# First two bodies of a software pipeline: normalisation, every other difference and the q/k evacuations on VectorE, the q/k norms behind the angles

### What is the reference?

```python
q = _l2norm(to_heads(q))
k = _l2norm(to_heads(k))
cos = jnp.einsum('bhsd,bhtd->bhst', q, k)
g_dist = jnp.arccos(jnp.clip(cos, -1.0 + EPS, 1.0 - EPS)) * SPHERE_RADIUS
attn_score = (1.0 + g_dist / BANDWIDTH ** 0.5) ** (-D_INTRINSIC - ALPHA)
...
h = h + _L0_attn_ref(_layernorm(h, axis=-1), L0_attn_w_qkv, L0_attn_b_qkv, L0_attn_w_out, L0_attn_b_out)
h = h + _L0_ffn_ref(_layernorm(h, axis=-1), L0_ffn_w_gate, L0_ffn_w_up, L0_ffn_w_down)
```

### What does the change do?

In body -2 VectorE normalises x1 of group 0, and already there takes the moments of group 1 and normalises it; ScalarE computes the second group's reciprocal deviation between its q/k evacuations. In body -1 VectorE takes the differences of the odd samples (GpSimd keeps the even ones), and evacuates q and k with their squares. ScalarE goes from its logarithms straight to the angles, and computes the inverse norms of group 1 behind them, once the logarithm table is back. TensorE's products with these norms wait accordingly. From body 0 on, the order of work is the one of before.

```diff
@@ -897,7 +898,8 @@
             def difference(g, s):
 
                 pool.wait_ge(ln_ready, g * G + s + 1)
-                pool.tensor_tensor(sc[0:S, s, :], lnp[0:S, s % 2, :], sc[0:S, s, :], ALU.subtract).then_inc(x_ready, 1)
+                pool.tensor_tensor(sc[0:S, s, :], lnp[0:S, s % 2, :], sc[0:S, s, :], ALU.subtract
+                                   ).then_inc(x_ready, 1 if g else 2)
...
@@ -932,7 +934,7 @@
                                        ALU.subtract, ALU.mult).then_inc(x1_ready, 1)
 
             def body(it, before, now):
-                out_, score, proj = 0 in now, 1 in now, 2 in now
+                out_, score, proj = 0 in now, 1 in now, 0 in now and 2 in now
...
@@ -944,15 +946,17 @@
                     normalise1(it + 2, range(3, NR))
                 if out_:
                     scale_values(it, 2)
-                if score:
+                if score and not out_:
+                    for s in range(0, G, 2):
+                        difference(it + 1, s)
+                if score and out_:
                     difference(it + 1, 0)
                 if out_:
                     scale_values(it, 3)
-                if score:
+                if score and out_:
                     for s in range(1, G - 1):
                         difference(it + 1, s)
-                    if out_:
-                        pool.wait_ge(x2_ready, (it + 1) * NR)
+                    pool.wait_ge(x2_ready, (it + 1) * NR)
                     difference(it + 1, G - 1)
                 for u in range(4 if 2 in now else 0):
...
@@ -983,8 +987,12 @@
             def logs(it, s):
 
                 act.wait_ge(clip_ready, it * 2 * G + 2 * s + 2)
-                if s >= 2:
+                if s >= 2 and it:
                     act.wait_ge(x_ready, it * G + s - 1)
+                elif s >= 2 and s % 2:
+                    act.wait_ge(first_odd_ready, s // 2)
+                elif s >= 2:
+                    act.wait_ge(x_ready, s)
                 act.activation(lnp[0:S, s % 2, :], sc[0:S, s, :], ACT.Ln, bias=1.0)
                 act.activation(sc[0:S, s, :], sc[0:S, s, :], ACT.Ln, bias=1.0, scale=-1.0).then_inc(ln_ready, 1)
...
@@ -1016,6 +1024,8 @@
 
                 if step == "tanh":
                     act.wait_ge(x_ready, g * G + 2 * k + 2)
+                    if g == 0:
+                        act.wait_ge(first_odd_ready, k + 1)
...
@@ -1062,7 +1072,7 @@
                         out_turned(it, (s - 5) // 2)
                     if 0 in now and s not in OUT_ON_DVE:
                         weighted_out(it, s)
-                    if s == 0 and 2 in now and it < 0:
+                    if s == 0 and now == {2}:
...
@@ -1079,13 +1089,16 @@
                     logs(it + 1, n)
                 if 0 in now and 2 not in now:
                     rstd(rstd2, mv2, mv2_ready, it, rstd2_ready, rstd_order(it, 2))
-                for u in range(8 if 2 in now else 0):
+                late_norms = 1 in now and 0 not in now
+                for u in range(8 if 2 in now and not late_norms else 0):
                     qk_raw(it + 2, u)
                     if u == 1 and 0 in now:
                         rstd(rstd2, mv2, mv2_ready, it, rstd2_ready, rstd_order(it, 2))
                     if u == 4:
                         qk_norm(it + 2, 0)
-                if 2 in now:
+                    if u == 5 and now == {2}:
+                        rstd(rstd1, mv1, mv1_ready, it + 3, rstd1_ready, rstd_order(it + 1, 1))
+                if 2 in now and not late_norms:
                     qk_norm(it + 2, 1)
...
@@ -1096,6 +1109,9 @@
                         angle(it + 1, *ANGLES_AT[u])
                 if 1 in now:
                     act.preload_act_table_set(LN_EXP)
+                    if late_norms:
+                        for k in range(2):
+                            qk_norm(it + 2, k)
                     if it + 3 < NG:
                         rstd(rstd1, mv1, mv1_ready, it + 3, rstd1_ready, rstd_order(it + 1, 1))
                     for k, step in POWERS:
@@ -1172,6 +1188,27 @@
                 dve.scalar_tensor_tensor(out=dst, in0=bank(u % 4, HALF), scalar=1e12,
                                          in1=dst, op0=ALU.min, op1=ALU.mult).then_inc(unit_ready, 1)
 
+            def first_difference(s):
+
+                dve.wait_ge(ln_ready, s + 1)
+                dve.tensor_tensor(sc[0:S, s, :], lnp[0:S, s % 2, :], sc[0:S, s, :], ALU.subtract
+                                  ).then_inc(first_odd_ready, 1)
+
+            def qk_raw(g, u):
+
+                f, hf = UNIT_OF[u]
+                raw = unit_place(u, qT, kT)
+                dve.wait_ge(qk_done, g * 8 + u + 1)
+                dve.tensor_scalar(raw, bank(4 + NUMBER["qk", u] % 4, HALF), w.q_bias[:, f:f + 1], None, ALU.add
+                                  ).then_inc(raw_ready, 1)
+                if u >= 4:
+                    dve.wait_ge(n2_done, g * 2 + 1)
+                dve.wait_ge(raw_ready, g * 8 + u + 1)
+                dve.tensor_tensor(sq[:, u % 4, :], raw, raw, ALU.mult).then_inc(sq_ready, 1)
+
+            def normalise1(g):
+                normalise(x1, h_in, mv1, rstd1, mv1_ready, rstd1_ready, g, x1_ready)
...
@@ -1242,14 +1279,18 @@
                     key_mass(it, 0)
                 for t in (2, 3) if down else ():
                     result(it - 1, t)
-                if proj:
-                    if not out_:
-                        moments1(it + 2)
+                first = now == {2}
+                second = score and proj and not out_
+                if first:
+                    moments1(it + 2)
+                    normalise1(it + 2)
                 for s in range(G):
                     if out_ and s in OUT_ON_DVE:
                         weighted_out(it, s)
                     if score:
                         clip(it + 1, s)
+                        if second and s and s % 2 == 0:
+                            first_difference(s - 1)
...
@@ -1262,8 +1303,15 @@
                     head_out(it, G - 1)
                     for t in range(NR):
                         residual(it, t, before)
+                if second:
+                    first_difference(G - 1)
                 if proj:
                     turned(x1T, x1T_lo, "x1T", x1_tr, x1_high, x1T_ready, it + 2)
+                if second:
+                    for u in range(8):
+                        qk_raw(it + 2, u)
+                if first or second:
+                    moments1(it + 3)
                 if out_:
...
@@ -1275,8 +1323,10 @@
                 for u in range(UNITS):
                     if out_:
                         mlp_unit(it, u)
-                    if u == MOMENTS1_AT and 2 <= it + 3 < NG:
+                    if u == MOMENTS1_AT and out_ and it + 3 < NG:
                         moments1(it + 3)
+                    if u == 0 and first:
+                        normalise1(it + 3)
                     for n in K_AT.get(u, ()) if proj else ():
...
@@ -1349,7 +1399,7 @@
             def head_sums(it, k, now):
 
                 g = it + 2
-                if k:
+                if k and g != 1:
...
@@ -1361,7 +1411,9 @@
             def norms_back(it, k):
 
                 g = it + 2
-                pe.wait_ge(inv_ready, g * 2 + k + 1)
+                pe.wait_ge(inv_ready, g * 2 + (2 if g == 1 else k + 1))
+                if g == 1 and k:
+                    pe.wait_ge(unit_ready, g * 8 + 4)
...
@@ -1469,9 +1521,12 @@
                         qk_proj(it, u, before, now)
                         if u == 4:
                             head_sums(it, 0, now)
-                    norms_back(it, 0)
+                    if it + 2 != 1:
+                        norms_back(it, 0)
                     qk_proj(it, 7, before, now)
                     head_sums(it, 1, now)
+                    if it + 2 == 1:
+                        norms_back(it, 0)
```

More of the change, by code:

```diff
@@ L749, in transformer @@
         ln_ready, x_ready = sem("ln_ready"), sem("x_ready")
+        first_odd_ready = sem("first_odd_ready")
         tanh_ready, atan_ready = sem("tanh_ready"), sem("atan_ready")
```

### Where does the old version spend its time?

One profiled execution on the slowest core, in us unless ns is written; L12 is line 12 of the kernel. 1 busy time (PEld: TensorE's weight loads), 2 busy tenths in 40 slices (PEclk: granted clock), 3 DMA queues, 4 the chain that ended last, 5 costly groups with the idle time before them and its releaser, 6 DMA issues.

```text
span 1001.0 us, 17710 instructions
## 1 busy us (share of the span) xinstructions
PE 787.9 (79%) x7154; PEld 654.0 (65%) x7154; DVE 627.0 (63%) x1369; ACT 644.6 (64%) x690; POOL 495.9 (50%) x433
## 2 busy tenths in 40 slices
PE   4978562665188988898989788979888898979788
PEld 3854221453167776687768677867777687868587
DVE  0555633264297578657865975697579658866652
ACT  0212130369968896789778868977896789779220
POOL 3033323487166556646754575475556643744021
PEclk9989665768569999999999999999998999889879
DMA  9830001201001100100010011000000000010000
GB/s 301 290 109 1 0 11 34 63 1 32 0 2 32 33 2 28 41 24 1 28 64 1 29 32 33 1 29 33 33 1 29 32 2 1 28 33 1 28 1 28
DMA packets 23314, 36.89 MB, mean 37 GB/s; under 512 B 1425, under 2 KB 20497, under 8 KB 23105
## 3 DMA queue, kind: packets, MB, share of 16 engines
q1 hardware_dynamic: 21344, 29.40, 8.8%
q0 software_dynamic: 1888, 6.36, 2.0%
HBM read 30.05 MB, written 10.75 MB: 41 GB/s over the span
## 4 chain that ended last, share of the span: by engine, by line
PE 38%; DVE 23%; ACT 14%; issue 4%; POOL 3%; DVEq 1%; DMA 0%; SPq 0%; POOLq 0%; ACTq 0%
PE ps L1381 11%; DVE key_mass L1197 6%; PE ps L1442 4%; DVE scores L1163 4%; PE ps L1297 4%; PE ps L1399 4%; PE ps L1316 3%; PE ps L1422 3%; DVE stats L1111 3%; ACT scores L1019 3%; ACT scores L1022 3%; PE ps L1412 3%; PE ps L1345 2%; ACT scores L1040 2%; ACT scores L1037 2%
## 5 line engine op out<-in xcount | busy, mean ns | idle before, releaser
L900 POOL TENSOR_TENSOR scores<-ln_one_plus_cos,scores 82x1312 f32<-82x1312 f32 x64 | 190.4, 2986 | 64.7 <-DVE h_in L1148 42.4
L1197 DVE TENSOR_REDUCE key_mass<-scores 82x16 f32<-82x1312 f32 x64 | 94.9, 1482 | 32.5 <-ACT scores L1040 32.5
L893 POOL TENSOR_TENSOR v_weighted<-v_weighted 82x256 f32<-82x256 f32 x64 | 39.1, 611 | 142.2 <-DVE v_weighted L1200 142.1
L1163 DVE TENSOR_SCALAR scores<-ps 82x1312 f32<-82x1312 f32 x64 | 96.4, 1506 | 18.4 <-PE ps L1316 18.3
L1381 PE MATMUL ps<-x2T,w_gate_up 128*128 128x328 f32 x384 | 94.7, 328 | 15.3 <-DVE oT L1179 11.4
L1179 DVE TENSOR_TENSOR oT<-ps,oT 128x328 f32<-128x328 f32 x96 | 47.6, 496 | 88.2 <-ACT oT L1031 87.4
L1316 PE MATMUL ps<-qT,kT 32*82 32x164 f32 x1024 | 60.3, 356 | 45.1 <-DVE scores L1163 43.1
L1381 PE MATMUL ps<-x2T_lo,w_gate_up 128*128 128x328 f32 x384 | 90.6, 318 | 5.6 <-DVE x2T_lo L1141 5.6
L915 POOL CAST hidden_high<-oT 128x328 fp32r<-128x328 f32 x64 | 29.3, 457 | 127.7 <-DVE oT L1183 127.7
L1381 PE MATMUL ps<-x2T,w_gate_up_lo 128*128 128x328 f32 x384 | 90.4, 316 | 0.0
L988 ACT ACTIVATE ln_one_plus_cos<-scores 82x1312 f32<-82x1312 f32 x64 | 82.4, 1287 | 7.8 <-POOL scores L900 6.2
(11 more groups left out here) (200 smaller groups left out, 2060.1 us busy)
## 6 DMA issues: line engine op xcount, KB each, us to landing
h_in<-tokens SPq DMA_DIRECT2D x8, 640.0 KB, 4.4
h_bias<-tokens SPq DMA_DIRECT2D x8, 640.0 KB, 4.4
out<-h SPq DMA_DIRECT2D x8, 640.0 KB, 3.4
tokens<-in_txt SPq DMA_DIRECT2D x1, 4928.0 KB, 35.9
patches<-in_patches SPq DMA_DIRECT2D x1, 2304.0 KB, 22.3
patches<-in_patches SPq DMA_DIRECT2D x1, 1536.0 KB, 17.4
h_in<-tokens SPq DMA_DIRECT2D x8, 128.0 KB, 4.4
h_bias<-tokens SPq DMA_DIRECT2D x8, 128.0 KB, 4.3
```

The costliest lines, as they stand in the source:

```text
L900: pool.tensor_tensor(sc[0:S, s, :], lnp[0:S, s % 2, :], sc[0:S, s, :], ALU.subtract).then_inc(x_ready, 1)
L1163: dve.tensor_scalar(sc[0:S, s, :].rearrange("p (b n) -> p b n", b=4), ps[0:S, 0:4, 0:2 * PAIR], -1.0 + COS_EPS, 1.0 - COS_EPS, ALU.max, AL ...
L1197: dve.tensor_reduce(mass[0:S, k % 2, at], sc[0:S, 2 * k + i, :].rearrange("p (h q) -> p h q", q=S), AX.X, ALU.add).then_inc(mass_ready, 1)
```

### What were the times without the change?

| what | value |
|---|---|
| time, median of 3 | 1001.99 us (1000.81 to 1004.78) |
| profiled execution | 1002.96 us, span 1001.0 us |
| busy over the span | PE 79%, ACT 64%, DVE 63%, POOL 50% |
| granted TensorE clock 200 to 270 us; 270 to 360 us; 360 to 455 us | 0.67; 0.87; 0.98 |
| PE busy 270 to 360 us | 79.06 us |
| body -2: POOL normalises x1 of group 0 (six tiles) | from 175.05 us, 7.25 us |
| body -1: one pair of logarithms on ACT | 1.30 + 1.28 us |
| body -1: differences on POOL, one each | 2.99 us |
| body -1: q spread over its zeroed halves on POOL (`q_heads`) | from 238.47 us, 5.57 us |
| ACT: tanh and arctan of group 0 | 242.76 to 261.13 us |
| ACT: first power of group 0, logarithm and exponential | from 262.77 us, 2.37 + 2.39 us |
| VectorE waits for the first power, then begins body 0 | 267.60 us |

### Did it help?

Faster: a run takes 0.71% less time than it did.

The changed kernel takes 995.9 us (median of 8 runs, 989.77 to 997.34) where the kernel before takes 1002.25 us (median of 8): ratio 0.9929, 95% interval 0.9905 to 0.9953, so 0.5 to 1.0% faster. The forecast was 989.5 us with 985 to 995 as its range.

The account below looks back on a forecast made before the run. The serial start ahead of body 0 was taken as the bound: the first scaling of the values moves from 269.48 to about 257 us, so 1001.99 - 12.5 = 989.5 us, range 985 to 995 with 8 chances in 10.

Parts of the forecast that it names:

- the 6.1 us of body -2 and the start of body -1: Ahead of the first clip: VectorE normalising group 0 saves 5.2 us, moving group 1's moments about another 1 us.
- The clips: Body -1: clips keep their pace; odd differences mostly fit VectorE's waits for TensorE, costing perhaps 1 us.
- The give-back on GpSimd: Behind the late norms GpSimd spreads q (5.6 us) and adds the bias (3.44 us) until about 257 us.
- what is saved stays saved: The eight bodies behind the serial start are untouched, so the 12.5 us gained at the first scaling reach the end.
- The rival named in the prediction: Body 0: TensorE's clock stays at 0.67 instead of 0.87, matmuls take 23.6 us longer, about 1013 us; slower: chance 0.03.

### Why the prediction missed its range

The direction and the mechanism were right, the size was not: 12.5 us forecast, 6.4 measured between the medians. About half of the missing 6.1 us was lost in the serial start, and about half behind it. Stretches are counted from the layer's first table load on ScalarE to GpSimd's first scaling of the values, with which body 0 gets going, and from there to the end.

**The main cause of the gain.** The q/k evacuations and norms left ScalarE's way ahead of the angles, in a start whose logarithms ended earlier. With the evacuations and norms put back ahead of the angles, and the rest of the change kept, the kernel took 1005.84 us, against 995.9 with the whole change and 1001.51 for the kernel before beside it. The move of the evacuations and norms alone took 998.6 us, against 1002.02 beside it. Neither part gives the whole gain by itself: from the layer's first table load to the first scaling of the values the move alone saves 4.33 us, the rest alone loses 1.37, both save 9.42. Part of that loss may come from the odd differences on VectorE, behind which the transposed x1 is copied out for the next products (up to 3.0 us); the rest without them was not run.

**The step that failed first: the 6.1 us of body -2 and the start of body -1.** The prediction took 5.2 us from the normalisation of group 0 (7.3 to 2.0 us) and 1 us from the moments, 6.1 us at the first clip. Measured from the layer's first table load the first clip moved from 36.12 to 32.68 us, 3.44 us. Two things are missing.
- TensorE's transposes of the first tiles had run beside GpSimd's normalisation. From the start of the normalisation to the end of the transposes it was 8.43 us before (175.05 to 183.48) and 4.28 after (175.62 to 179.90): 4.15 saved, not 5.2. Two durations were subtracted where the stage behind them had overlapped. The end of the transposes, before and after, on the chains of waits:

```profile
182.35 1.13 PE ps L1330 x4
```

```profile
177.06 2.84 PE ps L1380 x12
```

- VectorE's normalisation of group 1 took 4.22 us and not 2.02, because GpSimd spread q at the same time, and the scaling of k stood behind it. With that normalisation moved to where GpSimd is idle, its tiles took 410 ns instead of 817 and the first clip came 1.24 us earlier. The Trainium skill, page "SBUF — State Buffer", section "SBUF: two separate sides", says that VectorE, with an instruction in a two-port mode or with two inputs in SBUF, and GpSimd take one pair of ports under an exclusive lock, and that the loser waits for the whole instruction. The trace agrees for VectorE: its six tiles took 0.70 us each beside GpSimd's multiplications of 0.73 each, about one tile per multiplication. It does not for GpSimd, whose own instructions grew by 5% only. In which mode these tiles ran, no run shows.

**The clips.** That the odd differences on VectorE would cost about 1 us was right: first to last clip took 21.48 us before and 22.60 after. What was not asked is whether they gain anything. With all differences back on GpSimd, which no longer had x1 ahead of them, the angles' table came 0.50 us earlier and the time was 992.56 us, not distinguishable from the changed kernel's by the intervals.

**The give-back on GpSimd.** It was foreseen in kind: behind the late norms GpSimd spreads q and then adds the bias while the key mass waits. The key mass was ready about 257.9 us, the first scaling came at 260.70. With the bias moved ahead of the spreading of q the first scaling came 2.33 us earlier. Spreading q began at 251.77 and not near 248 (0.64 us of it is the later start of the layer, the rest the late clips above). In all the first scaling came 3.1 us later after the first table load than forecast (93.13, not 257 - 166.93 = 90.07); 2.7 of these were already lost at the first clip. What the prediction did not name is that VectorE, too, has work behind the late norms: the first power ended at 254.69 us, but VectorE scaled k until 256.15 before it began the key mass.

**The step that failed second: what is saved stays saved.** The prediction took the bodies behind the start as untouched. From the first scaling to the end the kernel before took 731.52 us and the changed one 733.90, with the same matmuls, and the layer began 0.64 us later: together 3.0 us, in one profile each. In the eight profiles of this study, of nearly equal work, this stretch was 726.7 to 733.9 us, and the runs of the changed kernel alone spread over 7.6 us (989.77 to 997.34). So it is measured that less arrived than was saved, but not shown that the change itself makes the bodies longer.

The rival named in the prediction, a low clock through body 0, did not come: 270 to 360 us had 0.92 after and 0.87 before, and counted from the first scaling to the next group's, the clock was 0.87 in both, over 94.86 us after and 95.01 before. Nor was there more low clock in all. TensorE's granted clock drops from its full level to half (2.4 to 1.2 GHz) for some microseconds in each body, and in windows of 1 us these drops sum to about 75 us behind the first scaling before and after alike. What differs is where they fall: a full body with its drop 15 to 17 us behind its first scaling took about 1.4 us less than one with it 24 to 25 us behind, over all eight profiles. Of the second to sixth such stretches the kernel before has two with the early drop and the changed kernel one; the sixth went from 91.54 to 93.16 us. The last two stretches add 1.0 us.

The Trainium skill, page "TensorE: Matmul & The Clock Gate", section "What's actually happening", says of a kernel's start that the number of matmuls at the low clock differs between runs of one kernel. That is said of the first matmuls alone; here the mean clock of the whole span differs between runs of the changed kernel (0.908 in the run of 989.77 us, 0.902 in that of 997.34).

**What stays open.** Why a drop falls where it does, whether that follows from when body 0 starts, and whether its place makes a body longer or only goes with it. With the bias added ahead of the spreading of q, the time was 8.8 us lower where 2.33 were saved at the first scaling; in its profile the low clock behind the first scaling sums to 57 us instead of 75, and the 436 matmuls of the last body had 0.95 of the full clock instead of 0.86, 67.45 us instead of 71.88. With the bias added twice there, the first scaling came 3.58 us later and the time rose by 2.1 us. Both are told by one profile each behind the first scaling.

### What carries over to other kernels?

When work leaves one engine's critical stretch, ask what its consumers' queues hold behind it: the late norms made the spreading of q and a bias addition, free before, part of the chain. Moving the bias (3.44 us) ahead of them brought the first scaling 2.33 us earlier; the rest of the step from 995.9 to 987.07 us lies outside this stretch and is not explained by it. Between VectorE and GpSimd price a moved elementwise operation by what the other engine does at that moment, and subtract stages by their ends and not by the durations of one engine. A saving of under 1% at the front of a long pipeline can be changed by several microseconds behind it, with TensorE's clock and with the place of its drops, so read the start and the rest apart.

### What did the runs show of the hardware?

- A 128x256 fp32 subtract-and-multiply of VectorE took 410 ns alone and 817 ns beside GpSimd's 128x328 fp32 multiplications, which went from 738 to 774 ns.
- An 82x1312 fp32 subtraction of VectorE took 1.52 us alone and 4.21 us when it began 0.6 us behind GpSimd's 3.41 us addition; it ended about 1.4 us behind the addition.
- The same 6424 matmuls behind the first scaling took 726.7 to 733.9 us over these kernels, and the granted clock of the last body was 0.86 to 0.95 in the four that are shown.
- With one drop to half the clock in a full body, the body took 93.4 to 94.0 us with the drop 15.5 to 17.4 us behind its first scaling (11 bodies), and 94.8 to 95.2 with it 24.3 to 25.4 us behind (21 bodies).
